# Second attention: the 24 fills of two PSUM banks dealt anew to eight steps

## What was changed

The same 24 fills are listed in another order and dealt otherwise to the eight steps. "pv" 0 and 1 of a batch move from step 7 of its own body to steps 0 and 1 of the next (their entry in LATE, the number of bodies by which a fill lags its batch, goes from 0 to the default of 1), "r" 1 moves one body later, the "yt" fills from steps 1 to 3 to steps 3 to 6, each behind an "o" fill, and "q" 0 from step 3 to step 7. The four normalisations of x on VectorE come one step later each.

```diff
-FILLS1 = ((("q", 2), ("nt", 3), ("r", 2)),
-          (("q", 3), ("yt", 0), ("r", 3)),
-          (("pv", 2), ("yt", 1), ("pv", 3), ("yt", 2)),
-          (("yt", 3), ("o", 0), ("q", 0)),
-          (("o", 1),),
-          (("o", 2), ("nt", 0)),
-          (("o", 3), ("nt", 1), ("r", 0)),
-          (("q", 1), ("pv", 0), ("pv", 1), ("nt", 2), ("r", 1)))
+FILLS1 = ((("q", 2), ("r", 1), ("pv", 0), ("nt", 3)),
+          (("pv", 1), ("r", 2)),
+          (("pv", 2), ("q", 3), ("pv", 3), ("r", 3)),
+          (("o", 0), ("yt", 0)),
+          (("o", 1), ("yt", 1)),
+          (("nt", 0), ("o", 2), ("yt", 2)),
+          (("nt", 1), ("o", 3), ("yt", 3)),
+          (("q", 0), ("r", 0), ("q", 1), ("nt", 2)))
 FILL1_ORDER = [f for step in FILLS1 for f in step]
-LATE = {("nt", 3): 2, ("r", 2): 2, ("r", 3): 2, ("q", 2): 0, ("q", 3): 0, ("pv", 0): 0, ("pv", 1): 0, ("q", 0): -1,
-        ("q", 1): -1, ("yt", 0): -1, ("yt", 1): -1, ("yt", 2): -1, ("yt", 3): -1}
+LATE = {("nt", 3): 2, ("r", 1): 2, ("r", 2): 2, ("r", 3): 2, ("q", 2): 0, ("q", 3): 0, ("q", 0): -1, ("q", 1): -1,
+        ("yt", 0): -1, ("yt", 1): -1, ("yt", 2): -1, ("yt", 3): -1}
...
-NORM1_AT = {3: (2, 0), 4: (2, 1), 1: (1, 2), 2: (1, 3)}
+NORM1_AT = {4: (2, 0), 5: (2, 1), 2: (1, 2), 3: (1, 3)}
```

## The program it belongs to

```python
q = (x @ wq + bq).reshape(B, SQ, N_HEADS, D_HEAD)
k = (y @ wk + bk).reshape(B, SKV, N_HEADS, D_HEAD)
v = (y @ wv + bv).reshape(B, SKV, N_HEADS, D_HEAD)
scores = jnp.einsum('bqhd,bkhd->bhqk', q, k) / jnp.sqrt(jnp.asarray(D_HEAD, x.dtype))
attn = jax.nn.softmax(scores, axis=-1)
out = jnp.einsum('bhqk,bkhd->bqhd', attn, v).reshape(B, SQ, D_EMBED)
return out @ wo + bo
...
x = x + jnp.tanh(g_xattn[1]) * _L1_xattn_ref(_layernorm(x, axis=-1), ctx_768, ...)
```

## The kernel as it stood

| | before |
|---|---|
| time, median of 3 | 3941.38 us |
| the profiled execution's own time | 3940.56 us |
| its span | 3938.5 us |
| TensorE matmuls busy | 3699.6 us (94%) |
| VectorE busy | 2924.7 us (74%) |
| ScalarE busy | 1903.8 us (48%) |
| GpSimd busy | 1098.4 us (28%) |
| mean granted TensorE clock | 0.97 |

### Its profile

One profiled execution on the slowest core, in us unless ns is written; L12 is line 12 of the kernel. 1 busy time (PEld: TensorE's weight loads), 2 busy tenths in 40 slices (PEclk: granted clock), 3 DMA queues, 4 the chain that ended last, 5 costly groups with the idle time before them and its releaser, 6 DMA issues. The chain is left out here.

```text
span 3938.5 us, 62704 instructions
## 1 busy us (share of the span) xinstructions
PE 3699.6 (94%) x21884; PEld 2925.5 (74%) x21884; DVE 2924.7 (74%) x4545; ACT 1903.8 (48%) x2703; POOL 1098.4 (28%) x1008
## 2 busy tenths in 40 slices
PE   7899999999899999999979999849999999999998
PEld 4556665566468889889965555549999999999997
DVE  5567766676658788787737888578888788888885
ACT  2555555556445555554425445314444444444443
POOL 2222211222001111111026565313333434333332
PEclk9999999999899999999989999959999999999999
DMA  4010010100248787776640221126877777776874
GB/s 161 29 32 13 29 34 31 32 11 20 81 160 277 245 284 248 263 272 204 205 158 34 74 93 54 49 87 206 238 235 234 229 217 238 237 238 208 237 234 128
DMA packets 386958, 596.53 MB, mean 151 GB/s; under 512 B 26559, under 2 KB 192511, under 8 KB 386559
## 3 DMA queue, kind: packets, MB, share of 16 engines
q1 hardware_dynamic: 352575, 521.68, 39.7%
q0 software_dynamic: 24864, 58.54, 6.8%
q10 hardware_dynamic: 9368, 14.33, 1.0%
HBM read 535.36 MB, written 59.12 MB: 151 GB/s over the span
## 5 line engine op out<-in xcount | busy, mean ns | idle before, releaser
L1282 DVE TENSOR_TENSOR e_all<-e_all_raw,e_WH 128x2048 fp32r<-128x2048 f32 x240 | 545.5, 2289 | 36.5 <-ACT e_WH L1276 22.9
L1441 PE MATMUL bank<-e_xh,e_WH 128*128 128x256 f32 x1984 | 563.6, 284 | 9.5 <-issue 9.5
L1441 PE MATMUL bank<-e_xh,e_all 128*128 128x256 f32 x1984 | 562.5, 284 | 0.0
L1441 PE MATMUL bank<-e_xl,e_WH 128*128 128x256 f32 x1984 | 562.5, 284 | 0.0
L1276 ACT ACTIVATE e_WH<-e_all_raw 128x2048 fp32r<-128x2048 f32 x240 | 458.3, 1910 | 189.0 <-DMA e_all_raw<-in_w 188.8
L1494 PE MATMUL bank<-e_WH,e_hh 128*128 128x512 f32 x1192 | 473.7, 397 | 0.0
L1494 PE MATMUL bank<-e_WH,e_hl 128*128 128x512 f32 x1192 | 468.3, 393 | 0.0
L1441 PEld LDWEIGHTS bank<-e_xh,e_WH 128*128 128x128 f32 x1984 | 379.4, 191 | 14.7 <-issue 13.7
L1441 PEld LDWEIGHTS bank<-e_xl,e_WH 128*128 128x128 f32 x1984 | 379.4, 191 | 0.9
L1441 PEld LDWEIGHTS bank<-e_xh,e_all 128*128 128x128 f32 x1984 | 379.4, 191 | 0.0
L1517 ACT ACTIVATE e_sil<-bank 128x256 f32<-128x256 f32 x248 | 95.2, 384 | 367.0 <-PE bank L1441 362.3
(11 more groups left out here) (380 smaller groups left out, 9242.6 us busy)
## 6 DMA issues: line engine op xcount, KB each, us to landing
e_all_raw<-in_w SPq DMA_DIRECT2D x320, 512.0 KB, 5.0
f_wl_raw<-in_w SPq DMA_DIRECT2D x120, 1024.0 KB, 6.3
e_all_raw<-in_w SPq DMA_DIRECT2D x80, 1024.0 KB
e_rest_raw<-in_w SPq DMA_DIRECT2D x72, 1024.0 KB, 5.5
f_X<-in_x SPq DMA_DIRECT2D x32, 256.0 KB, 2.7
f_R<-in_x SPq DMA_DIRECT2D x32, 256.0 KB, 4.3
x<-f_R SPq DMA_DIRECT2D x32, 256.0 KB, 2.0
a_X<-x SPq DMA_DIRECT2D x32, 256.0 KB, 4.8
```

The costliest lines, as they stand in the source:

```text
L1282: dve.tensor_tensor(self.WL(p), self.raw(p), self.WH(p).bitcast(F32), ALU.subtract).then_inc(self.w_ready.sem, 1)
L1441: mm = nc.tensor.matmul(up[n % RING][:, q * ROWS:q * ROWS + ROWS], w, xx[:, c, :], start=(c == 0 and i == 0), stop=(c == DC - 1 and i == 2))
```

## Measured

Slower: a run takes 0.74% more time than it did.

The kernel became slower: 3969.94 us, median of 4 runs (3969.54 to 3972.53), against 3941.49 us before in the same comparison. The ratio is 1.0074 with a 95% interval from 1.0062 to 1.0086. The profiled execution spans 3967.8 us, 29.3 us more than before; TensorE is busy 3700.7 us of it and VectorE 2925.1 us, so the work is the same and the waits are more.

A forecast was written before the change was run, and what follows sets the result against it. TensorE was taken to set the second attention's pace; 9.1 us of extra idle and 10.8 us of low clock made about 20 us, three quarters of it 15 us less: 3926 us, 8 times in 10 between 3913 and 3939.

The forecast's parts named there:

- the second attention is where the change acts: Roughly 2,100 to 2,500 us of the trace, where TensorE sets the pace; no work added or removed.
- about 20 us of idle time and low clock: Second half of the second attention: 9.1 us of extra TensorE idle plus 10.8 us from the granted clock of 0.91.
- step 2 with its four short fills: Two "pv" and two "yt" fills: VectorE spends about 7 us in this step, TensorE under 6, so TensorE waits.
- a wait of 2.10 us in one step 2: The next transpose waits for a bank that ScalarE copies only after exp, which waits for VectorE.
- the idle time of four windows: TensorE idle 4.1, 4.1, 4.0 and 2.2 us in the 40 us windows from 2200, 2320, 2360 and 2400.
- the new deal balances TensorE and VectorE step by step: Steps 0 to 2: about 20.6 us TensorE, 20.8 VectorE; steps 3 to 6: 6.0 to 6.5 on both; step 7: VectorE catches up.
- the 20.8 and 10 us of the sum: Row-duration estimates: 20.8 us of VectorE work in steps 0 to 2, 10 us of TensorE work in step 7.
- The rival that I named: Step 1: VectorE enters late, TensorE waits some 3 us in eight batches, clock falls, 3955 us; slower by over 0.2%: 0.09.

## Afterwards

### Why the prediction was wrong

Main cause of the outcome: the new order of the fills put two copies on ScalarE into worse places, and each made another engine wait. With those two places alone put back (the output projection ahead of the transposition of the normalised result in steps 5 and 6, and batch 0's keys prepared behind its query fills) the kernel took 3948.6 us instead of 3969.9. Against the kernel before, run beside it, that is 10.2 us slower instead of 28.5. In the traces of those two kernels 22.3 of the 31.5 us by which the second attention had grown were gone. The forecast was 3926 us, 15 us faster.

1. *That the second attention is where the change acts and that no work is added* held. Everything behind it took 1380.0 us before and after, and TensorE's busy time moved by 1.1 us.

2. *That about 20 us of idle time and low clock were to be had there* held, but not for this change. Moving only GpSimd's bias adds and gathers from steps 5 and 6 to steps 2 and 3 in the old kernel gave 3915.6 us, 25.8 us less than before.

3. *That the cause was step 2 with its four short fills* was the first step that failed, and the reason why no gain came; points 4 to 6 are why a loss did. I read a wait of 2.10 us in one step 2 and let it stand for the idle time of four windows. The timeline rows behind the forecast were of steps 2 and 3 of that batch, and steps 5 and 6 held the larger loss. There VectorE's add of the gated result, 0.65 us long when undisturbed, took 4.20 and 3.87 us because it ran into GpSimd's residual and share operations, and TensorE waited 3.94 us behind the first of them. With the bias adds moved and the old step 2 kept, batches 2 to 5, which had taken 63.6, 58.4, 65.1 and 64.1 us, took 57.1 to 57.4 us, at a granted clock of 1.00. From 2160 to 2400 us the matmuls' waits for copies of the gated result fell from 8.3 to 1.6 us, while those of the "yt" transposes for ScalarE only fell from 5.3 to 4.3 us. The new deal did nothing to these adds (3.97 and 3.62 us), and the four batches took 250.7 us instead of 251.2.

4. *That the new deal balances TensorE and VectorE step by step* failed in two steps of eight. In batches 3 to 5 steps 0 to 2 took 20.9 us together and step 7 took 9.8, close to the 20.8 and 10 us of the sum, and steps 3 and 4 took 6.4 and 6.3. But steps 5 and 6, also put at 6.0 to 6.5 us from undisturbed rows, took 9.8 and 9.5 us in batches 2 to 5, held by the long adds of point 3, and 8.1 us in batches 6 and 7. There the sum left out that in these two steps the new lists put "nt" (the transposition) ahead of "o" (the output projection), a part of the diff that the description of the change doesn't name. With it the gated copy came after the reciprocal that releases GpSimd, and the add started 0.08 us behind the share instead of 0.16 us ahead of it: 2.25 us instead of 0.65. With the long adds of steps 5 and 6 all but gone from both kernels (one of 1.46 us is left), the middle from first to last row maximum takes 431.1 us with the old deal and 434.9 with the new one, so the balance itself brought nothing.

5. *The start*, from the stage's first instruction to its first scores, was not in the sum at all, and it was +12.4 us: the fourth transposed tile of x was copied behind an 11.12 us wait for the key and value loads, because its fill had moved behind the place where ScalarE prepares keys. With that preparation alone moved the start was back at 32.5 us (43.4 after, 31.0 before).

6. *The end*, from the last row maximum to the last copy of router logits, was not in the sum either, and it was +11.6 us. Without "q" fills in the last batch nothing covers VectorE's late copy of the router's bank, and TensorE waits 7.15 us and works on at the low clock. Copying that bank earlier took 3.7 us off the end, putting the "o" fills first took 2.9 us off in a run of its own. Moving the deferred work back into step 7, though in another order than the old one, made the end longer, 54.7 us. What the remaining microseconds of the end are due to was not separated; with both main causes removed it was still 8.7 us longer than before.

7. *The rival that I named* (TensorE waits some 3 us a batch for the router's banks, 3955 us) had the direction and not the mechanism. From 2160 to 2400 us after the change the weight loads waited 3.4 and 1.5 us in total for logits copies, four times each, so under 1 us a time; the large waits were on ScalarE's "nt" copies, 10.6 us of matmul waits in total.

### What to carry to other kernels

When a shared order of work is dealt anew, walk every engine's program through it, and the first and last bodies apart from the steady one: a copy that slips behind one unrelated wait can cost as much as the hoped-for gain (here 12.4 us against 15). Before an idle window is put down to one step, read a full period of the pipeline and look for instructions far above their own shortest duration; here one line whose maximum was 4.2 us against a minimum of 0.65 us was worth 25.8 us. Where VectorE and GpSimd are released by the same event, which of them starts first by a tenth of a microsecond may decide the step (here 0.16 us ahead against 0.08 us behind), so keep GpSimd's other work out of the steps in which VectorE has such an add, and its input ready early.

### What the runs showed of the hardware

An add on VectorE with both inputs in SBUF, 128x512 fp32, took 0.65 us when it started 0.16 us ahead of a GpSimd tensor operation and 2.25 us when it started 0.08 us behind one of 1.79 us. It took 3.6 to 4.2 us where GpSimd had two tensor operations back to back: the waiting add did not get in between them, although by the record it had been started 0.04 to 0.63 us before the first of the two. A gather of GpSimd was running when each of these long adds started. That alone does not hold an add: with the bias adds and gathers moved, adds that started about 0.5 us into a gather took 0.65 us. With the first tensor operation 0.64 us behind its start, an add of the kernel before took 0.65 us; with 0.62 or 0.63 us, three others took 4.20 us. The Trainium skill, page "SBUF — State Buffer", section "SBUF: two separate sides", says that VectorE, with two inputs in SBUF, and GpSimd, when it reads SBUF, share a pair of ports as an exclusive lock: whichever starts first holds it for the whole instruction while the other blocks. By that rule the 2.25 us agree: the rest of the 1.79 us share and the add's own time. The long adds do not agree with it: by the record they had started first, and they waited for both GpSimd operations all the same. Here the measurement decides; why they lost is open.

The clock did not fall behind every wait. With the old deal and the bias adds moved it stayed at 1.00 in every window of 40 us from 2200 to 2440 us, with a wait of 1.14 us in step 2. Nor did a busier TensorE go with a higher clock: in the kernel after with the bias adds moved, TensorE was busy only 218.8 of these 240 us and had a clock of 1.00 in all six windows, while before the change it was busy 221.6 us at a mean of 0.95. Behind the 7.15 us wait at the end of the kernel after, the next transpositions ran at twice their duration.
